# Routing for 128 experts: from a stage of its own into the causal attention before it

### What does this kernel compute?

```python
def _L1_ffn_ref(x, wg, we):
    E, C = 128, 64
    xt = x.reshape(-1, d)
    logits = xt @ wg
    gates = softmax(logits)
    e1 = argmax(gates); mask1 = one_hot(e1, E)
    e2 = argmax(where(mask1 > 0, -inf, logits)); mask2 = one_hot(e2, E)
    g1, g2 = gates at e1, e2, divided by max(g1 + g2, eps)
    loc1 = cumsum(mask1, axis=0) at e1 - 1
    counts1 = mask1.sum(axis=0)
    loc2 = cumsum(mask2, axis=0) at e2 + counts1[e2] - 1
    v1, v2 = loc1 < C, loc2 < C
    buf[e1 * C + min(loc1, C - 1)] += xt * v1
    buf[e2 * C + min(loc2, C - 1)] += xt * v2
    yb = einsum('ecd,edf->ecf', buf, we)
    y = g1 * v1 * yb[idx1] + g2 * v2 * yb[idx2]

h = h + _L1_attn_ref(_layernorm(h), ...)   # causal, per batch
h = h + _L1_ffn_ref(_layernorm(h), ...)    # ranks run over all batches
```

### What does the change do?

The norm and logits of batch b-1 are computed tile by tile while batch b attends, the ranks and first-choice row stores of batch b-2 as well. Behind the last batch stay the ranks of batch 2, all of batch 3, and the second choices. The one-hot rows of all tiles are kept (hot5), and the counting of hot rows becomes a step of its own (count). The sum of the exponentials is taken from ScalarE's accumulator with one activation per tile instead of one over all logits and a reduction. Second choices are found batch by batch, so that their stores start with the first batch's. The loops over batches are unrolled. Cut to its core, engine by engine:

```diff
@@ TensorE
+            def turn_row(t, bank):
+                pe.wait_ge(act_xa5, t + 1)
+                for c in range(KC):
+                    m = nc.tensor.transpose(ps[:, bank, P * c:P * (c + 1)], xa5[:, t, P * c:P * (c + 1)], ident[:, :])
+                m.then_inc(pe_xaT5, 1)
+            def logits(t, bank):
+                pe.wait_ge(act_xaT5, t + 1)
+                for c in range(KC):
+                    m = nc.tensor.matmul(ps[:, bank, D:D + NE2], xaT5[:, t % 2, c, :], wg[:, c, :], start=(c == 0), stop=(c == KC - 1))
+                m.then_inc(pe_lg5, 1)
+            def rank(b, banks):
+                pe.wait_ge(dve_hot5, b + 1)
+                if b:
+                    pe.wait_ge(dve_hsum, b)
...
+                for t in range(NT):
+                    dst = ps[:, banks[t // 2], D * (t % 2):D * (t % 2 + 1)]
+                    m = nc.tensor.matmul(dst, tri5[:, 0, :], pair(t), start=True, stop=(b == 0 and t == 0))
+                    for before in range(t):
+                        m = nc.tensor.matmul(dst, tri5[:, 1, :], pair(before), start=False, stop=(b == 0 and before == t - 1))
+                    if b:
+                        m = nc.tensor.matmul(dst, tri5[:, 1, :], hsum[:, :, :].rearrange("p k e -> p (k e)"), start=False, stop=True)
+                m.then_inc(pe_rank5, 1)
@@ project(b)
+                        if t == 3 and b >= 2:
+                            pe.wait_ge(dve_lg5, NT * (b - 1))
...
+                        if t == 0 and b >= 2:
+                            logits(NT * (b - 1) - 1, 3)
@@ attend(b)
                     scores(0)
                     scores(1)
+                    if b >= 2:
+                        pe.wait_ge(dve_v4, b + 1)
+                        rank(b - 2, (1, 3, 7))
                     for i in range(NT):
...
+                        if b and i:
+                            logits(NT * (b - 1) + i - 1, 5 if i - 1 < 3 else 3)
...
+                        if i == 1 and b >= 2:
+                            pe.wait_ge(dve_rank5, b - 1)
                         for j in range(i + 1):
                             m = nc.tensor.matmul(ps[:, 6 + i % 2, 0:D], PT4[:, i % 2, j, :], V4[:, j, :], ...)
                         m.then_inc(pe_pv4, 1)
+                        if b:
+                            row_turn(i)
@@ two_experts()
-                route(1, wg, NE2, rank)
+                b = NB - 1
+                logits(NT * b - 1, 3)
+                pe.wait_ge(dve_h4, G)
+                homes = (0, 2, 4, 6, 0)
+                for i in range(NT):
+                    if i == 1:
+                        rank(b - 1, (1, 5, 7))
...
+                    turn_row(NT * b + i, homes[i])
+                    if i:
+                        logits(NT * b + i - 1, homes[i - 1])
+                logits(G - 1, homes[NT - 1])
...
+                rank(b, (1, 3, 5))
@@ ScalarE, causal()
+                for b in range(NB):
+                    attend(b)          # with turned5 of batch b-1 between the exponentials
+                    deviations(b)      # Sqrt of five columns
+                    if b + 1 < NB:
+                        for i in range(NT):
+                            rows5(NT * b + i)
+                        if b:
+                            sums5(b - 1)
@@ GpSimd
+            for b in range(NB):
+                pool.wait_ge(act_xa5, NT * (b + 1))
+                pool.wait_ge(dve_to5, b + 1)
+                scatter(b, 0)
+            pool.wait_ge(rows5_out[0][0], 16 * NT * (NB - 1))
+            homes(0, NB - 1, 1)
...
+            for b in range(NB):
+                if b == NB - 1:
+                    pool.wait_ge(rows5_out[0][1], 16 * NT)
+                    homes(b, NB, 1)
...
+                pool.wait_ge(dve_to5, NB + b + 1)
+                scatter(b, 1)
@@ VectorE, project(b)
+                        if t == 1 and b:
+                            if b >= 2:
+                                take_logits(NT * (b - 1) - 1, 3)
+                            variances(b - 1)
...
+                    if b:
+                        scales5(b - 1)
+                    if b >= 2:
+                        best_two(NT * (b - 1) - 1)
+                        hots(b - 2)
@@ VectorE, attend(b)
+                        if b and i:
+                            take_logits(NT * (b - 1) + i - 1, 5 if i - 1 < 3 else 3)
...
+                        if i == 0 and b >= 2:
+                            first_rows(b - 2, (1, 3, 7))
+                        if i == 1 and b >= 2:
+                            count(b - 2)
+                        if i and b:
+                            best_two(NT * (b - 1) + i - 1)
@@ VectorE, steps
+            def best_two(t):
+                dve.wait_ge(dve_lg5, t + 1)
+                link5(nc.vector.max(m85[:, t % NT, :], lgb5[:, t % (2 * NT), :]))
+                nc.vector.max_index(i85[:, t % NT, :], m85[:, t % NT, :], lgb5[:, t % (2 * NT), :]).then_inc(best_chain, 1)
+            def first_rows(b, banks):
...
+                for t in range(NT):
+                    for k in range(2):
+                        ins = nc.vector.tensor_tensor_reduce(out=junk[:, t, k, :], in0=hot5[:, NT * b + t, k, :],
...
+                nc.vector.tensor_tensor(to5[:, 0, tiles], over5[:, :], row5[:, :], ALU.add).then_inc(dve_to5, 1)
+            def count(b):
...
+                link5(nc.vector.tensor_reduce(hred[:, :, :].rearrange("p k e -> p (k e)"),
+                                              hot5[:, tiles, :, :].rearrange("p m k e -> p (k e) m"), AX.X, ALU.add))
...
+                    nc.vector.tensor_tensor(hsum[:, :, :], hsum[:, :, :], hred[:, :, :], ALU.add).then_inc(dve_hsum, 1)
@@ VectorE, two_experts()
+                variances(b)
+                take_logits(NT * b - 1, 3)
+                best_two(NT * b - 1)
+                scales5(b)
+                hots(b - 1)
+                for i in range(NT):
+                    take_logits(NT * b + i, homes[i])
+                    best_two(NT * b + i)
+                    if i == 0:
+                        first_rows(b - 1, (1, 5, 7))
+                        count(b - 1)
+                hots(b)
+                first_rows(b, (1, 3, 5))
+                count(b)
+                dve.wait_ge(pe_count5, 1)
...
```

More of the change, by code:

```diff
@@ L185, in fusion_kernel @@
         iota5 = tb("iota5", [P, NE2])
+        lrstd5 = tb("lrstd5", [P, G])
+        lbias5 = tb("lbias5", [P, G])
+        xaT5 = tb("xaT5", [P, 2, KC, P])
+        lgb5 = tb("lgb5", [P, 2 * NT, NE2])
+        m85 = tb("m85", [P, NT, 8])
+        i85 = tb("i85", [P, NT, 8], U32)
+        nb5 = tb("nb5", [P, G])
+        bm5 = tb("bm5", [P, NT, 2])
+        ejunk = tb("ejunk", [P, NT, NE2])
+        hot5 = tb("hot5", [P, G, 2, NE2], BF16)
+        hred = tb("hred", [P, 2, NE2])
+        hsum = tb("hsum", [P, 2, NE2], BF16)
+        junk = tb("junk", [P, NT, 2, NE2])
+        over5 = tb("over5", [P, NT])
+        row5 = tb("row5", [P, NT])
+        loc = tb("loc", [P, G, 2])
+        c1 = tb("c1", [P, NE2])
+        add5 = tb("add5", [P, G])
+        w5 = tb("w5", [P, G, 2])
+        v5 = tb("v5", [P, G, 2])
+        den = tb("den", [P, G])
+        rowf = tb("rowf", [P, G])
+        to5 = tb("to5", [P, 2, G], U32)
+        dest5 = tb("dest5", [P, 2, GP], U32)
+        xa5 = tb("xa5", [P, G, DW])
         turn4 = ExitStack()
@@ L348, in fusion_kernel @@
         ring_in = [sem(f"ring_in{k}") for k in range(RING // LOAD)]
+        dve_st5 = sem("dve_st5")
+        dve_var5 = sem("dve_var5")
+        act_std5 = sem("act_std5")
+        dve_ln5 = sem("dve_ln5")
+        act_xa5 = sem("act_xa5")
+        pe_xaT5 = sem("pe_xaT5")
+        act_xaT5 = sem("act_xaT5")
+        pe_lg5 = sem("pe_lg5")
+        dve_lg5 = sem("dve_lg5")
+        dve_nb5 = sem("dve_nb5")
+        act_den5 = sem("act_den5")
+        dve_hsum = sem("dve_hsum")
+        pool_home5 = sem("pool_home5")
         dve_hot5 = sem("dve_hot5")
@@ L757, in logits @@
                     ins.then_inc(pe_lg, 1)
[L758 to L772, removed]
+                turn(0, True)
+                logits(0, True)
+                with pe.Fori(1, GG) as g:
+                    turn(g, False)
+                    logits(g, False)
             def one_expert():
                 pe.wait_ge(late_in, 16 * N_LATE)
-                route(0, rw, NE1)
+                route(rw, NE1)
                 pe.wait_ge(dve_hot, 1)
@@ L866, in project, with attend @@
                     m.then_inc(pe_v4, 1)
-                def attend(b, last):
+                def attend(b):
+                    last = b == NB - 1
                     def scores(i):
@@ L872, in scores @@
                             pe.wait_ge(act_p4, NT * b + i - 1)
+                        if i == QT and b >= 2:
+                            pe.wait_ge(dve_rank5, b - 1)
                         for lo, hi in ((0, min(P * (i + 1), S)), (S, P * (i + 1))):
@@ L878, in scores, with row_turn @@
                         m.then_inc(pe_s4, 1)
```

(175 more changed lines are left out.)

219 lines of the change are left out of this document (91 added, 128 removed).

### Where does the old version spend its time?

How to read it: one execution, slowest core, us unless ns; L and a number is a source line. 1 busy time by engine, 2 the same in 40 slices (tenths; PEclk the granted TensorE clock), 3 DMA queues, 4 the chain that set the end, 5 groups by cost and what they waited for, 6 DMA issues and landing times.

```text
span 1374.9 us, 14846 instructions
## 1 busy us (share of the span) xinstructions
PE 1001.4 (73%) x4569; PEld 517.6 (38%) x4570; DVE 786.9 (57%) x1268; ACT 474.3 (34%) x790; POOL 170.4 (12%) x217
## 2 busy tenths in 40 slices
PE   7998978889888988863656179992799855138780
PEld 2323333344224332341226047661466644014340
DVE  3703689967997589946983312225355556602224
ACT  1165346523663246625215023331222243002120
POOL 1000000000000000000000422221000002645551
PEclk8899999999899899986885589996799977569995
DMA  2099203202230202202318411113600000029966
GB/s 89 9 328 277 73 33 123 72 0 73 86 116 27 70 4 106 106 0 108 123 53 355 188 60 58 55 39 104 255 1 0 0 1 11 21 85 357 372 213 226
DMA packets 70449, 147.02 MB, mean 107 GB/s; under 512 B 10839, under 2 KB 55054, under 8 KB 66432
## 3 DMA queue, kind: packets, MB, share of 16 engines
q1 hardware_dynamic: 62912, 138.68, 28.9%
q0 software_dynamic: 7488, 7.70, 1.7%
HBM read 115.46 MB, written 43.69 MB: 116 GB/s over the span
## 4 chain that ended last, share of the span: by engine, by line
PE 35%; DVE 28%; issue 19%; POOL 5%; ACT 5%; DMA 5%; another core or an unknown queue 1%; SPq 1%; POOLq 1%; DVEq 0%; ACTq 0%
DVE hst L1369 11%; PE ps L560 5%; DVE hC L1377 5%; PE ps L538 5%; PE ps L948 3%; PE ps L858 3%; DVE mxn L1316 2%; DMA ys_dram<-yo,dest 2%; PE ps L648 2%; PE ps L903 2%; PE ps L670 2%; POOL ys_dram L1268 2%; PE ps L876 2%; PE ps L661 1%; PE ps L864 1%
## 5 line engine op out<-in xcount | busy, mean ns | idle before, releaser
L670 PE MATMUL ps<-hC,ident 128*128 128x512 f32 (+1 forms) x384 | 156.3, 548 | 72.5 <-DVE hC L1377 72.5
L1316 DVE TENSOR_REDUCE mxn<-ps 128x2 f32<-128x1024 f32 x128 | 151.2, 1220 | 70.7 <-PE ps L560 70.0
L1369 DVE TENSOR_TENSOR_SCAN hst<-dA,dBu 128x1180 f32<-128x1180 f32 x64 | 166.9, 2607 | 0.5
L1037 ACT ACTIVATE Ph<-ps 128x1024 f32<-128x1024 f32 x128 | 124.1, 1022 | 93.8 <-PE ps L648 93.8
L670 PEld LDWEIGHTS ps<-hC,ident 128*128 128x128 f32 x384 | 72.4, 202 | 185.3 <-DVE hC L1377 116.6
L560 PE MATMUL ps<-Kh,Qh 32*128 32x512 f32 x512 | 108.8, 680 | 16.2 <-DVE mxn L1316 13.8
L648 PE MATMUL ps<-Qh,Kh 32*128 32x512 f32 x512 | 91.4, 690 | 5.0 <-ACT Ph L1037 4.8
L1253 POOL COPY xa<-home 128x20 f32<-128x20 f32 x1 | 0.2, 218 | 722.9 <-DMA home<-in_home 722.9
L948 PE MATMUL ps<-ring,xgT 128*64 128x256 f32 x512 | 74.5, 415 | 19.0 <-DVE yo L1742 15.2
L1360 DVE TENSOR_TENSOR dBu<-dtu,bc 128x1180 f32<-128x1180 f32 x64 | 87.8, 1377 | 0.0
L1377 DVE TENSOR_TENSOR hC<-hst,bc 128x1180 f32<-128x1180 f32 x64 | 86.7, 1360 | 0.0
(11 more groups left out here) (233 smaller groups left out, 1443.9 us busy)
## 6 DMA issues: line engine op xcount, KB each, us to landing
bc<-bc_dram SPq DMA_DIRECT2D x64, 590.0 KB, 3.7
ring<-in_we SPq DMA_DIRECT2D x16, 2048.0 KB, 9.6
W<-in_w SPq DMA_DIRECT2D x14, 1024.0 KB, 18.3
xs_dram<-zeros SPq DMA_DIRECT2D x1, 8224.0 KB, 43.1
xg<-xs_dram SPq DMA_DIRECT2D x16, 514.0 KB
yg<-ys_dram SPq DMA_DIRECT2D x12, 640.0 KB, 7.9
ys_dram<-zeros SPq DMA_DIRECT2D x1, 5120.0 KB, 47.9
xs_dram<-zeros SPq DMA_DIRECT2D x1, 4112.0 KB, 18.0
```

The lines of the kernel that those rows point to most:

```text
L670: m = nc.tensor.matmul(tail[:, lo:hi], ident[:, :], state[:, lo:hi], start=False, stop=(n == NS - 1), skip_group_check=True)
L1037: nc.scalar.activation(Ph[:, n % 2, 2 * g:2 * g + 2, :], ps[:, 2 * g:2 * g + 2, :], ACT.Exp, scale=float(HD) ** -0.5).then_inc(act_p, 1)
L1316: nc.vector.tensor_reduce(slots32(mxn[:, hg % 2, i, :])[:, 2 * g:2 * g + 2, HD], ps[:, 2 * g:2 * g + 2, :], AX.X, ALU.max, negate=True).th ...
L1369: nc.vector.tensor_tensor_scan(hst[:, k % 2, :, :].rearrange("p c t -> p (c t)"), dA[:, k % 2, :, :].rearrange("p c t -> p (c t)"), dBu[:, ...
```

### What were the times without the change?

| what | us |
|---|---|
| profiled execution, its own time | 1377.14 |
| its span in the profile | 1374.9 |
| TensorE busy / VectorE / ScalarE / GpSimd | 1001.4 / 786.9 / 474.3 / 170.4 |
| one batch of the causal stage (the second) | 1007.93 to 1040.49 |
| last result row of the causal stage | 1105.60 |
| first scale of the new norm ready | 1108.44 |
| hot rows of groups 0 to 4 | 1120.72, 1132.21, 1143.75, 1155.26, 1172.07 |
| first and last first-choice store starts | 1156.35, 1189.27 |
| first and last second-choice store starts | 1193.60, 1217.87 |
| first load of an expert's rows in the chain | 1220.35 |
| last expert's result stored in the chain | 1346.37 |

### What was expected?

TensorE was taken to pace the causal stage, and a serial routing chain with no engine full to bound the 113 us behind it. 1376 - 43 saved in the tail + 27 added in attention = 1360 us, range 1338 to 1384.

### What happened to the run time?

Faster: a run takes 1.5% less time than it did.

The changed kernel takes 1356.72 us (median of six runs, 1351.5 to 1362.25) against 1378.28 us before: ratio 0.9848, 95% interval 0.9821 to 0.9874, 1.5% faster. Its profiled execution took 1351.5 us, with a span of 1349.5.

What follows compares the result with a forecast made beforehand.

Steps and rivals of the forecast that it cites:

- the last batch's norm, logits and two rank rounds: Behind the last causal batch: norm and logits of batch 3, ranks of batches 2 and 3, 31 us by present operations.
- the first stores: Behind the last batch: five first-choice row stores and the homes take 7 us.
- the second: Behind the last batch: all twenty second-choice stores at 1.28 us each, 26 us with their gaps.
- a stall: Beside the row stores: the earlier stall of 5.2 us can come again, so 70 us is counted instead of 64.
- a saving of 43 us: From the last causal row to the last row store, 113 us before: the tail falls to 70, saving 43.
- 5 us in batch 1 and 11 in each of batches 2 and 3: Causal stage: work moved forward lengthens batch 1 by 5 us, batches 2 and 3 by 11 each, 27 in all.
- VectorE's rank readings and counts stand ahead of copies that TensorE waits for: Causal batches: VectorE's first ranks and counts, about 6 us, stand in order before copies TensorE needs.
- 7 us more on TensorE in each of batches 2 and 3: Causal stage: routing moved forward adds about 7 us of TensorE work to each of batches 2 and 3.
- VectorE's added work: Causal stage: routing moved forward adds about 16 us of VectorE work to each of batches 2 and 3.
- stores that stall the attention: Slower case, chance 0.13: stores stall attention and queues block; 50 us more there, 35 saved, 1391 us.
- queues that block each other: Same slower case, chance 0.13: both queues block each other twice over, with stalling stores, giving 1391 us.

### Why was the prediction right?

**The main cause.** The routing of 128 experts was a serial chain in which no engine was full; now most of it lies over the causal attention. With the same new code, but all of it behind the attention, the kernel took 1379.56 us, 0.9987 of the kernel before (0.996 to 1.0013); laid over the attention it took 1357.14 us, 0.984 (0.9803 to 0.9877). So the overlap is the gain, 22 us; the unrolled loops and the batchwise second choices bring nothing in sum (2 to 7 us less behind the attention, some 10 more in the experts).

**Which part of the overlap.** With norm, logits and choice of the first three batches in the attention, and the ranks of all four batches behind it, the kernel took 1370.9 us. Moving norm, logits and choice is therefore worth 8.7 us (107.4 to 83.6 us behind the attention, 15 more in it), and moving the ranks of two batches another 13.8 (83.6 to 64.5 behind, 3.4 more in it). The stores that now run early are worth nothing: held back until the last row of the attention they gave 1353.93 us, with the same 65 us behind it, because ten stores of 1.28 us end before the next batch's row numbers are there.

**The chain left behind the attention.** The prediction put the last batch's norm, logits and two rank rounds at 31 us, the first stores at 7, the second at 26: 64, and 70 with a stall. The trace after has 30.5 (1121.9 to 1152.42), 7.1 (to 1159.52) and 25.9 (to 1185.42): 63.5. Durations of the same operations on nearly the same shapes, summed along the dependencies, gave this within 1 us. The 6 us for a stall of which the trace named no releaser were too many: it did not come again, in this kernel or in the second trace of the one before (109.6 us behind the attention, against 114.0 with the stall). The prediction said a saving of 43 us; 47 is the mean of two traces each, and some 43 of it are the overlap: with the same code all behind the attention that part took 107.4 us, against 64.8.

**The price in the attention.** The prediction said 5 us in batch 1 and 11 in each of batches 2 and 3, 27 in all. Measured were 2.9, 7.7 and 7.9, and over the whole stage 18. Its reason, that VectorE's rank readings and counts stand ahead of copies that TensorE waits for, does not carry the price. Another of its figures does: 7 us more on TensorE in each of batches 2 and 3 was about right (6.4 and 7.0), and TensorE's own added work is nearly all of the price. The whole stage in the kernel before, in the changed one and with the ranks of all batches behind the attention (window, its length, busy time of TensorE, of its weight loads, VectorE, ScalarE and GpSimd, granted clock, DMA share, GB/s), and below them TensorE's two main waits with no routing in the attention (us in total, times, longest):

```profile
968.48:1106.30 137.82, 122.07 (x524) 84.63 (x524) 69.89 (x191) 31.16 (x71) 0.00 (x0) 0.97 0.12 52
966.22:1121.90 155.68, 138.73 (x647) 97.95 (x648) 96.00 (x329) 52.00 (x128) 9.95 (x11) 0.97 0.12 50
972.34:1123.81 151.47, 135.84 (x612) 95.74 (x613) 86.14 (x279) 51.98 (x128) 0.21 (x1) 0.96 0.11 48
...
PE ps L927 <- ACT P L1241: 7.0, 4, 1.7
PE ps L940 <- DVE PT L1782: 5.6, 5, 1.1
```

Of the 17.9 us between the first two lines 16.7 are busy time of TensorE; the time in which it is not busy grew from 15.8 to 17.0 us. With no routing in the attention the stage took 136.4 us, 121.2 of them TensorE's, and with norm, logits and choice alone 151.5 and 135.8: again TensorE's own turns and logits, and 15 to 16 us beside them. VectorE's added work, 11.4 us in batches 2 and 3 each where the prediction said 16, lay almost wholly beside TensorE's: with no routing in the attention TensorE waits 5.6 us in the stage for its copies, in the changed kernel 7.8. Taking ranks and counts out of the attention shortened it by only 3.4 to 4.2 us. ScalarE works 5.8 us on the routing ahead of the first exponential of a batch, a table load of 1.28 us among it, but the changed kernel does not pay for that: TensorE's wait for these exponentials is 3.8 us in the stage, against 7.0 with no routing in it, since the ranks fill the gap. Without them it was 9.2, and behind a gap of 2.8 us the granted clock fell to 0.65 over 3.7 us, where it stays at 1.00 with them.

The page "ScalarE: Activation LUTs" of the Trainium skill (section "What ACT_TABLE_LOAD costs") gives 1283 ns for the load and about 2.66 us for a switch of the function set with a drain. The traces agree with the first number, 1.28 us. They don't show the second: with the ranks behind the attention, the rows ahead of such a load end at 1059.54, the load runs from 1059.56 to 1060.84, and the first exponential starts at 1060.86.

**What the sum left out.** The experts' loop was taken to last as before. It took 128.3 and 128.7 us in two traces of the kernel before, and 136.5 and 138.2 in two of the changed one. Busy times, clock and transfer share of the whole stage, first of the changed kernel (columns as above):

```profile
1186.90:1323.40 136.50, 102.12 (x640) 49.44 (x640) 28.36 (x80) 24.53 (x64) 65.77 (x80) 0.85 0.71 257
```

and of the kernel before:

```profile
1220.35:1348.55 128.20, 96.58 (x640) 47.90 (x640) 28.39 (x80) 24.42 (x64) 65.63 (x80) 0.90 0.76 274
```

The same 640 matrix products took TensorE 5.5 us longer at a lower granted clock, and the share of transfer time is lower (second traces: 96.6 us at 0.90 before, 102.2 at 0.86 changed). In the changed kernel results of two groups are stored 5.6 us apart and then none for 10 to 12; before, the distances in the first trace were 5.5 to 9.3 us, half of them 7.1. Waits for these result stores do not explain the difference: they make up 31% of the chain of work in the changed kernel's experts and 23% in the first trace of before, but 35% in its second trace, which begins with the same uneven distances and took 128.7 us all the same. The cause isn't the moved work, since the kernel with all routing behind has 138.7 us too. A pause of 2.2 us put into the second group brought 132.6 us and more even distances that were lost again half way. What in the new code makes the difference wasn't found.

**The way to a slower time.** The prediction named stores that stall the attention. They don't: with them the attention took 155.7 and 154.9 us, with the stores held back 155.3. It also named queues that block each other; the time in which TensorE is not busy in the attention grew by only 1.2 us.

**So the number was right by terms that cancel.** Attention 9 us too dear, chain 4 us too little saved, experts 9 us not foreseen: 1360 against 1356.72. That the saving in the chain would exceed the price in the attention was foreseen, and shown; that the sum came within 4 us is luck.

### What carries over to other kernels?

A serial chain between two stages can be priced well by its present operations: 64 us forecast, 63.5 measured. What a piece costs where it is moved to is given first by what it adds to the engine that sets the pace there: TensorE's added busy time was 16.7 of the 18 us, while VectorE's 11.4 us in a batch lay almost wholly beside it. A wait on the chain of work is worth what the next wait leaves of it: 5.6 us of ranks and counts in a batch were on the chain, and taking them away gave under 2. Work put into a gap of TensorE can be cheap, since the gap also costs clock; look for such a gap, and at what ScalarE has queued ahead of it, when placing the pieces.

### Not expected of the hardware

A gap of 2.8 us on TensorE inside the attention was followed by a granted clock of 0.65 over the next 3.7 us, of the two levels 1.2 and 2.4 GHz mixed, and of 0.50, that is 1.2 GHz, over 3 us at the same place of the next batch. Ten row stores that GpSimd issued beside the attention cost it nothing that can be seen. And the distance between the experts' result stores moved from alternating to even and from even to alternating within one execution, with some 9 us between the kernels.
